# Attention by pairs of heads, rotation once per pair, and a threshold search with three candidates per round, in a decoder layer on one core

## The chip, the core and the metric

The program is one kernel on one core of a Trainium2 chip. The metric is the device time of one execution in microseconds (us), as the median of several runs. Engines: TensorE (PE) multiplies matrices out of SBUF into PSUM banks; VectorE (DVE), ScalarE (ACT) and GpSimd (POOL) work on tiles; SyncE (SP) issues DMAs. Each engine runs its own list of instructions in order, and they meet at semaphores.

## The reference, cut to what matters

One decoder layer over 16 batches of 256 tokens of width 512, all in fp32:

```
x = x + attn(layernorm(x))                    # 16 heads of 128, causal; keys = values = x W_lat + b
x = x + xattn(layernorm(x), ctx, token ids)   # 16 heads of 128, plus 64 rotary dimensions per head
x = x + ffn(layernorm(x))                     # a shared expert and 7 routed ones
# xattn: q_c = q W_dq; q_nope = q_c W_uq; q_rope = rope(q_c W_qr); k_rope = rope(kv_c W_kr)
#   scores = (q_nope k_nope + q_rope k_rope) * scale, where 0 <= id - key <= 8, else -1e30; softmax; out W_o
#   rope(x) = [x1 cos - x2 sin, x1 sin + x2 cos] on the halves x1, x2 of the 64
# ffn: aff = sigmoid(x gate_w + bias); each token has its two best experts;
#   each expert keeps the 4096/7 tokens of highest aff among those that chose it
```

## The kernel before

Five blocks run one after the other, each with its own tiles: `self_attention` (tile names begin with `a_`), the weight setup of the cross-attention (`bw_`), the loop of `cross_attention` (`b_`), `shared_and_route` (`s_`) and the routed experts (`e_`). A block ends when its last DMA has landed.

**Products.** fp32 is carried as two parts, a high one that ACT copies (`_hi`) and a low one that DVE or POOL subtracts (`_lo`). `product` does one fp32 product as three matmuls: hi by hi, hi by lo and lo by hi (L93, L94, L95). So each PSUM result is emptied twice before it can be multiplied again: by ACT, then by DVE.

**Self-attention.** A loop over 16 batches (`Fori`) holds 16 heads written out. For each head PE does `query`, `probs_t` (transposes of the probabilities of this head into `t_ps`), `scores` of the next head into `s_ps`, `projected` of the head before (6 matmuls of 512 columns into the two `o_ps` banks) and `mixed` (probabilities times keys into `y_ps`; causality makes it 256 columns with the first 128 keys and 128 columns with the others). Between `scores` and `probs_t` of a head lies its softmax: DVE `masked`, ACT `exps` (two exponentials), DVE `normalize`. The pair of ACT and DVE then empties `t_ps` into `pt` and `y_ps` into `y`.

**Cross-attention.** The same shape, with `query` in two parts of 5 matmuls each: `qa_ps` holds the part without rotation, `qr_ps` the rotary part twice over (the weight `wr` has 128 columns per head, two copies of 64), which DVE multiplies by a table `qtrig` that has cosines above and sines below (`rotated`, L984). ACT copies the high part (L880), POOL subtracts the low part (`query` of POOL, L1112). The keys `kr` have a matching form, so that `scores` takes 6 matmuls per 128 rows: 3 with `q` and `kt`, 3 with `qr` and `kr`. PE's order for one head is

```
scores(unit, h + 1)
probs_t(unit, h)
query(unit, h + 2, h + 2)
if h >= 1:
    projected(unit, h - 1)
mixed(unit, h)
```

At the end of a batch stands the **border**: the last two heads of this batch, mixed with the transposed LayerNorm, keys and first queries of the next one (`norm_t`, `latent`, `query_latent`, `rotated_keys`, `latent_rows`). POOL also makes the next mask (`make_mask`, L1100 to L1106) and splits the next context (`context`, L1085), one piece at a head.

**Search.** An expert's threshold is found bit by bit: 30 rounds, three in each of 10 "searching" batches of the shared feed-forward. In a round DVE compares all scores with one candidate per expert (L1553), sums over tokens (L1555), PE adds over partitions, and DVE sets the bit (L1561 to L1567). Behind the 10 batches a chain of DVE steps makes the slots, POOL scatters tokens to `xg` (64 indirect DMAs, L1661) and 6 plain batches follow. The experts' block starts when the scatter and the last store have landed.

## Time and profile before

| what | value |
|---|---|
| median of 3 runs | 3339.75 us (3337.65 to 3340.09) |
| profiled execution | 3328.25 us, span 3326.4 us, mean granted clock 0.963 |
| busy share of the span | PE 93%, DVE 64%, ACT 48%, POOL 17% |
| matmuls, DVE, ACT, POOL instructions | 22252, 7109, 4443, 606 |

The rows that follow later come from the profiled execution, which is 11.5 us below the median of the runs. A busy share is an average over the whole span, so it doesn't say which engine sets the pace of a stage; the stages' windows do.

### The profile page before, as it was taken

The numbers are of one execution on the slowest core, as the hardware profiler recorded it, in microseconds if no ns is written. First come the engines' busy times: TensorE is split into PE (matmuls) and PEld (weight loads), VectorE is DVE, ScalarE is ACT, GpSimd is POOL, SyncE is SP. The second block draws the span as 40 slices with busy tenths as digits, with TensorE's granted clock in tenths as the row PEclk, the third lists the DMA queues.
The fourth block names the chain that finished last, engine by engine and source line by source line (L and its number), as shares of the span: only waits on it lengthen the run. The fifth ranks groups of instructions, "written<-read, shape, count | busy, mean of one in ns | idle before, by whom it ended". The sixth has DMA issues, their size and how long they took to land. (4 is left out here: it accounts for less than half of the span.)

```text
span 3326.4 us, 64821 instructions
## 1 busy us (share of the span) xinstructions
PE 3102.9 (93%) x22252; PEld 2908.0 (87%) x22252; DVE 2132.9 (64%) x7109; ACT 1585.6 (48%) x4443; POOL 559.5 (17%) x606
## 2 busy tenths in 40 slices
PE   5999999999999994999999999999999997898498
PEld 5999999999999993999999999999999996786497
DVE  5666666666666664677777777777777775676133
ACT  4544545545454553555454545455555544342254
POOL 1000000000000000222222222222222221003566
PEclk8999999999999997999999999999999998598799
DMA  3000000000000005000000000000000003312466
GB/s 130 20 19 19 19 19 25 32 19 19 19 19 19 19 19 169 1 25 25 25 25 25 25 25 25 7 18 25 25 25 25 25 25 116 125 44 82 149 156 155
DMA packets 86431, 148.77 MB, mean 45 GB/s; under 512 B 9934, under 2 KB 23630, under 8 KB 85888
## 3 DMA queue, kind: packets, MB, share of 16 engines
q1 hardware_dynamic: 76240, 131.46, 11.3%
q0 software_dynamic: 10160, 16.93, 2.4%
q8 instruction: 15, 0.25, 0.0%
q14 instruction: 16, 0.13, 0.0%
HBM read 96.96 MB, written 60.70 MB: 47 GB/s over the span
## 5 line engine op out<-in xcount | busy, mean ns | idle before, releaser
L1112 POOL TENSOR_TENSOR b_qr_lo<-b_tq,b_qr_hi 128x256 fp32r<-128x256 f32 x258 | 190.1, 737 | 1105.7 <-ACT b_qr_hi L880 1105.7
L894 ACT ACTIVATE b_pt_hi<-b_t_ps 128x512 fp32r<-128x512 f32 x256 | 153.3, 599 | 322.0 <-PE b_t_ps L1213 321.1
L996 DVE CUSTOM_DVE_ANT_0 b_pr<-b_s_ps,b_mask 128x256 f32<-128x256 f32 x514 | 197.7, 422 | 157.0 <-PE b_s_ps L95 150.6
L888 ACT ACTIVATE b_pr<-b_pr,b_top 128x256 f32<-128x256 f32 x514 | 257.5, 502 | 7.5 <-DVE b_top L996 6.2
L320 ACT ACTIVATE a_pr<-a_pr,a_top 128x128 f32<-128x128 f32 x257 | 103.4, 402 | 291.2 <-DVE a_top L406 291.2
L486 POOL TENSOR_TENSOR a_res<-a_res,a_bp 128x512 f32<-128x512 f32 x32 | 40.8, 1299 | 1112.2 <-DMA a_res<-in_x 1112.2
L988 DVE TENSOR_TENSOR b_q_lo<-b_qa_ps,b_q_hi 128x256 fp32r<-128x256 f32 x258 | 109.5, 424 | 158.1 <-ACT b_q_hi L882 158.1
L1007 DVE TENSOR_SCALAR b_pr<-b_pr,b_rinv 128x256 f32<-128x256 f32 x514 | 203.7, 438 | 9.1
L898 ACT ACTIVATE b_z_hi<-b_z_ps 128x256 fp32r<-128x256 f32 x256 | 98.6, 385 | 230.3 <-PE b_z_ps L95 228.7
L95 PE MATMUL a_o_ps<-a_wp_hi,a_y_lo 128*128 128x512 f32 x512 | 202.6, 396 | 0.0
L95 PE MATMUL b_o_ps<-b_wvo_hi,b_z_lo 128*128 128x512 f32 x512 | 201.7, 394 | 0.0
L93 PE MATMUL a_o_ps<-a_wp_hi,a_y_hi 128*128 128x512 f32 x512 | 201.6, 394 | 0.0
L94 PE MATMUL a_o_ps<-a_wp_lo,a_y_hi 128*128 128x512 f32 x512 | 201.3, 393 | 0.0
L94 PE MATMUL b_o_ps<-b_wvo_lo,b_z_hi 128*128 128x512 f32 x512 | 200.8, 392 | 0.0
L93 PE MATMUL b_o_ps<-b_wvo_hi,b_z_hi 128*128 128x512 f32 x512 | 200.3, 391 | 0.0
L93 PE MATMUL a_s_ps<-a_kt_hi,a_q_hi 128*128 128x128 f32 (+1 forms) x514 | 164.6, 320 | 14.9 <-DVE a_wp_lo L249 14.9
L1012 DVE TENSOR_TENSOR b_pt_lo<-b_t_ps,b_pt_hi 128x512 fp32r<-128x512 f32 x256 | 174.5, 682 | 0.9
L93 PE MATMUL b_s_ps<-b_kt_hi,b_q_hi 128*128 128x256 f32 x514 | 148.4, 289 | 14.1 <-DVE b_kr_lo L976 7.7
L93 PE MATMUL b_z_ps<-b_pt_hi,b_kn_hi 128*128 128x256 f32 x512 | 146.1, 285 | 11.5 <-DVE b_pt_lo L1012 11.5
L93 PE MATMUL a_q_ps<-a_xt_hi,a_wd_hi 128*128 128x256 f32 x516 | 153.4, 297 | 2.4 <-issue 2.4
L1213 PE MATMUL b_t_ps<-b_ident,b_pr 128*128 128x128 f32 x1024 | 153.7, 273 | 0.2 <-DVE b_pr L1007 0.2
L93 PE MATMUL a_x_ps<-a_xt_hi,a_wd_hi 128*128 128x256 f32 x516 | 151.1, 293 | 0.0
(366 smaller groups left out, 11621.3 us busy)
## 6 DMA issues: line engine op xcount, KB each, us to landing
e_xin<-xg SPq DMA_DIRECT2D x8, 1300.0 KB, 9.9
xg<-s_zeros SPq DMA_DIRECT2D x7, 1300.0 KB, 15.9
a_xin<-in_x SPq DMA_DIRECT2D x17, 512.0 KB, 3.5
b_xin<-x SPq DMA_DIRECT2D x17, 512.0 KB, 3.6
b_ctr<-in_ctx_t SPq DMA_DIRECT2D x17, 512.0 KB, 4.5
a_res<-in_x SPq DMA_DIRECT2D x16, 512.0 KB, 4.3
x<-a_res SPq DMA_DIRECT2D x16, 512.0 KB, 2.7
b_res<-x SPq DMA_DIRECT2D x16, 512.0 KB, 5.5
```

The source lines that it names most:

```text
L93: pe.matmul(out, lhs[0], rhs[0], start=first, stop=False)
L94: pe.matmul(out, lhs[0], rhs[1], start=False, stop=False)
L95: return pe.matmul(out, lhs[1], rhs[0], start=False, stop=last)
L320: act.activation(pr[n][:, 0:P], pr[n][:, 0:P], ACT.Exp, bias=top[n][:, 0:1], scale=-1.0, accum_out=rsum[n][:, 0:1])
L888: last = act.activation(pr[n][:, t, :], pr[n][:, t, :], ACT.Exp, bias=top[n][:, t:t + 1], scale=-1.0, accum_out=rsum[n][:, t:t + 1])
L894: act.activation(pt[0][:].rearrange("p k t -> p (k t)"), t_ps[:], ACT.Copy).then_inc(pt_hi, 1)
L988: v.tensor_tensor(q[h % 2][1][:], qa_ps[:, 0:S], q[h % 2][0][:].bitcast(F32), ALU.subtract).then_inc(qa_lo, 1)
L996: last = v.tensor_tensor_reduce(out=pr[n][:, t, :], in0=s_ps[:, t * S:(t + 1) * S], in1=mask[:, t, :], scale=-scale, scalar=3e38, op0=ALU.add,
L1007: last = v.tensor_scalar(pr[n][:, t, :], pr[n][:, t, :], rinv[n][:, t:t + 1], None, ALU.mult)
L1012: v.tensor_tensor(pt[1][:].rearrange("p k t -> p (k t)"), t_ps[:], pt[0][:].rearrange("p k t -> p (k t)").bitcast(F32), ALU.subtract).then ...
L1112: g.tensor_tensor(qr[h % 2][1][:], tq[h % 2][:], qr[h % 2][0][:].bitcast(F32), ALU.subtract).then_inc(qr_lo, 1)
L1213: last = pe.transpose(t_ps[:, at:at + P], pr[n][:, t, k * P:(k + 1) * P], ident[:])
```

## The change

**Self-attention.** Heads go in pairs (`Pair`, whose `done(j)` counts pairs where `Unit` counts heads). `pt` and `y` hold two heads side by side, `mixed` runs once per pair with twice the columns, and ACT and DVE empty `y_ps` once per pair. `projected` lags a pair behind and is split by `tiles`. The border now also holds queries 0 to 3, scores 0 to 2 and the transposes of heads 0 and 1 of the next batch; the loop opens with `mixed` of pair 0, and the prologue does the same for the first batch. The next batch's LayerNorm is cut into one piece more.

**Cross-attention.** The same pairs. One rotary product serves two heads (`wr` has 64 columns per head, so 128 columns are two heads). The rotation itself is spelled out: ACT copies `qr_ps` twice (`qp_hi`, `qplain`), POOL subtracts `qp_lo` and multiplies by the cosine, PE multiplies by a permutation matrix `swap` (`swapped`, 2 matmuls), DVE multiplies that by the sine, POOL adds, ACT copies the two halves of 64 rows into the `qr` of each head, and DVE subtracts their low parts into the other 64 rows. With the low rows stacked under the high ones, `scores` takes 2 matmuls with `qr` where it took 3. Inputs of a batch are loaded a batch earlier.

**Search.** 15 rounds of 2 bits, with three candidates per round: three comparisons, one sum over `over3` (768 elements per partition, before 224), a count of 24 columns. With three rounds per batch that is 5 searching batches and 11 plain ones.

```diff
-            def mixed(unit, h):
-                pe.wait_ge(y_lo, unit.done(h - 1))
-                pe.wait_ge(pt_lo, unit.done(h))
-                product(pe, y_ps[:, 0:S], [w[:, 0, :] for w in kn], [w[:, 0:S] for w in pt], True, False)
-                product(pe, y_ps[:, P:S], [w[:, 1, :] for w in kn], [w[:, S:PK] for w in pt], False,
-                        True).then_inc(y_mm, 1)
...
+            def mixed(pair, unit, j):
+                pe.wait_ge(y_lo, pair.done(j - 1))
+                pe.wait_ge(pt_lo, unit.done(2 * j + 1))
+                product(pe, y_ps[:], [w[:, 0, :] for w in kn],
+                        [w[:, 0:ST, :, :].rearrange("p c h q -> p (c h q)") for w in pt], True, False)
+                product(pe, y_ps[:, S:2 * S], [w[:, 1, :] for w in kn],
+                        [w[:, ST, :, :].rearrange("p h q -> p (h q)") for w in pt], False, True).then_inc(y_mm, 1)
...
-                mixed(unit, 0)
-                for h in range(1, H - 2):
-                    query(unit, h + 2, h + 2)
-                    probs_t(unit, h)
-                    scores(unit, h + 1)
-                    if h == 1:
+                mixed(pair, unit, 0)
+                for j in range(1, H // 2 - 1):
+                    a, b = 2 * j, 2 * j + 1
+                    query(unit, a + 2, a + 2)
+                    probs_t(unit, a)
+                    scores(unit, b)
+                    if j == 1:
                         pe.wait_ge(out_ready, now.done(1, SEED))
-                    projected(unit, h - 1)
-                    mixed(unit, h)
+                    projected(pair, a - 2, both)
+                    projected(pair, b - 2, both[:1])
+                    query(unit, b + 2, b + 2)
+                    probs_t(unit, b)
+                    scores(unit, a + 2)
+                    projected(pair, b - 2, both[1:])
+                    mixed(pair, unit, j)
...
+                def plain_rope(pair, j):
+                    act.wait_ge(qr_mm, pair.done(j))
+                    act.activation(qp[0][:], qr_ps[:, 0:S], ACT.Copy)
+                    act.activation(qplain[:], qr_ps[:, 0:S], ACT.Copy).then_inc(qr_out, 1)
+
+                def rope(unit, pair, j):
+                    if j:
+                        act.wait_ge(s_mm, unit.done(2 * j - 1))
+                    act.wait_ge(qr_rot, pair.done(j))
+                    for n in range(2):
+                        rows = slice(n * R, (n + 1) * R)
+                        act.activation(qr[n][rows, :], qrot[rows, :], ACT.Copy).then_inc(qr_hi, 1)
...
-                def rotated(unit, h):
-                    v.wait_ge(qr_mm, unit.done(h))
-                    v.tensor_tensor(tq[h % 2][:], qr_ps[:, 0:S], qtrig[:], ALU.mult).then_inc(qr_rot, 1)
...
+                def rotated(pair, j):
+                    v.wait_ge(swap_mm, pair.done(j))
+                    v.tensor_tensor(qsin[:], qr_ps[:, S:2 * S], ksin[:], ALU.mult).then_inc(sin_done, 1)
+
+                def rope(unit, a):
+                    for n in range(2):
+                        rows, other = slice(n * R, (n + 1) * R), slice((1 - n) * R, (2 - n) * R)
+                        v.wait_ge(qr_hi, unit.done(a + n))
+                        v.tensor_tensor(qr[n][other, :], qrot[rows, :], qr[n][rows, :].bitcast(F32),
+                                        ALU.subtract).then_inc(qr_lo, 1)
...
-                def query(unit, h):
-                    g.wait_ge(qr_hi, unit.done(h))
-                    g.tensor_tensor(qr[h % 2][1][:], tq[h % 2][:], qr[h % 2][0][:].bitcast(F32),
-                                    ALU.subtract).then_inc(qr_lo, 1)
+                def rotated(pair, j):
+                    g.wait_ge(qr_out, pair.done(j))
+                    g.tensor_tensor(qp[1][:], qplain[:], qp[0][:].bitcast(F32), ALU.subtract).then_inc(qp_lo, 1)
+                    g.tensor_tensor(qcos[:], qplain[:], kcos[:], ALU.mult).then_inc(cos_done, 1)
+                    g.wait_ge(cos_done, pair.done(j))
+                    g.wait_ge(sin_done, pair.done(j))
+                    g.tensor_tensor(qrot[:], qcos[:], qsin[:], ALU.add).then_inc(qr_rot, 1)
...
+                def rope(pair, j):
+                    pe.wait_ge(sin_done, pair.done(j - 1))
+                    from_latent(qr_ps[:, 0:S], wr, j % HP, qr_mm)
+
+                def swapped(pair, j):
+                    pe.wait_ge(qp_lo, pair.done(j))
+                    pe.matmul(qr_ps[:, S:2 * S], swap[:], qp[0][:], start=True, stop=False)
+                    pe.matmul(qr_ps[:, S:2 * S], swap[:], qp[1][:], start=False, stop=True).then_inc(swap_mm, 1)
...
-                        product(pe, s_ps[:, t * S:(t + 1) * S], [w[:, rows] for w in q[n]], [w[:] for w in kt], True,
-                                False)
-                        last = product(pe, s_ps[:, t * S:(t + 1) * S], [w[:, rows] for w in qr[n]], [w[:] for w in kr],
-                                       False, True)
+                        bank = s_ps[:, t * S:(t + 1) * S]
+                        product(pe, bank, [w[:, n, rows] for w in q], [w[:] for w in kt], True, False)
+                        pe.matmul(bank, qr[n][:, rows], kr[0][:], start=False, stop=False)
+                        last = pe.matmul(bank, qr[n][:, rows], kr[1][:], start=False, stop=True)
...
-                        last = product(pe, z_ps[:, 0:S], [w[:, k, :] for w in kn], [w[:, k, :] for w in pt], k == 0,
-                                       k == ST - 1)
+                        last = product(pe, z_ps[:], [w[:, k, :] for w in kn],
+                                       [w[:, k, :, :].rearrange("p h t -> p (h t)") for w in pt], k == 0, k == ST - 1)
...
-                    for h in range(H - 2):
-                        scores(unit, h + 1)
-                        probs_t(unit, h)
-                        query(unit, h + 2, h + 2)
...
+                    for j in range(1, HP - 1):
+                        a, b = 2 * j, 2 * j + 1
+                        rope(pair, j + 1)
+                        scores(unit, pair, b)
+                        probs_t(unit, a)
+                        query(pair, j + 1, 0)
+                        query(pair, j + 1, 1)
+                        swapped(pair, j + 1)
...
+                        projected(pair, a - 2, both)
+                        projected(pair, b - 2, both[:1])
+                        probs_t(unit, b)
+                        projected(pair, b - 2, both[1:])
+                        scores(unit, pair, a + 2)
+                        mixed(pair, unit, j)
                     norm_t(nxt, 0)
-                    latent(nxt, unit, H)
-                    scores(unit, H - 1)
+                    scores(unit, pair, H - 1)
+                    latent(nxt, pair, HP)
...
+                    query(pair, HP, 0)
+                    swapped(pair, HP)
+                    query(pair, HP, 1)
+                    mixed(pair, unit, HP - 1)
+                    rope(pair, HP + 1)
                     pe.wait_ge(kr_lo, nxt.done(1, 1))
-                    scores(unit, H)
...
+                    scores(unit, pair, H)
+                    projected(pair, H - 2, both)
+                    swapped(pair, HP + 1)
+                    scores(unit, pair, H + 1)
                     latent_rows(nxt)
+                    probs_t(unit, H)
+                    query(pair, HP + 1, 0)
+                    query(pair, HP + 1, 1)
+                    projected(pair, H - 1, both)
+                    probs_t(unit, H + 1)
+                    scores(unit, pair, H + 2)
+                    pe.wait_ge(kn_ready, nxt.done(1, 1))
+                    mixed(pair, unit, HP)
...
-    STEPS, LINKS = 30, 5
-    PER = 3
-    SEARCHED = STEPS // PER
+    BITS, DIGIT, LINKS = 30, 2, 6
+    TRIED = 2 ** DIGIT - 1
+    ROUNDS, PER = BITS // DIGIT, 3
+    SEARCHED = ROUNDS // PER
...
-                v.tensor_tensor(used(over), used(score), wide(cand[:].bitcast(F32)), ALU.is_ge).then_inc(search, 1)
+                for n in range(TRIED):
+                    last = v.tensor_tensor(used(over3[:, n, :, :]), used(score), wide(cand[:, n, :].bitcast(F32)),
+                                           ALU.is_ge)
+                last.then_inc(search, 1)
                 v.wait_ge(search, val(PER * LINKS, k * LINKS + 1 + SEED))
-                v.tensor_reduce(cnt[:, 0:E], used(over).rearrange("p t e -> p e t"), AX.X, ALU.add).then_inc(counted, 1)
+                v.tensor_reduce(cnt3[:], over3[:].rearrange("p k t e -> p k e t"), AX.X, ALU.add).then_inc(counted, 1)
...
-                v.scalar_tensor_tensor(add[:], count_ps[:, 0:EP], CAP - 0.5, bit[:], ALU.is_gt, ALU.mult).then_inc(
-                    search, 1)
+                v.scalar_tensor_tensor(passed[:].rearrange("p k e -> p (k e)"), count_ps[:, 0:TRIED * EP], CAP - 0.5,
+                                       bits[:].rearrange("p k e -> p (k e)"), ALU.is_gt, ALU.mult).then_inc(search, 1)
                 v.wait_ge(search, at_link(2))
+                v.tensor_reduce(add[:], passed[:].rearrange("p k e -> p e k"), AX.X, ALU.max).then_inc(search, 1)
+                v.tensor_scalar(bits[:], bits[:], DIGIT, None, ALU.logical_shift_right).then_inc(search, 1)
+                v.wait_ge(search, at_link(4))
                 v.tensor_tensor(thr[:], thr[:], add[:], ALU.bitwise_or).then_inc(search, 1)
```

How the instructions of PE stand in the loop of the cross-attention before, from the second half of `mixed` of one head into the scores of the next (`b_z_ps` is mixed, `b_s_ps` scores; a row is one instruction, with the tiles that it writes and reads and the shape):

```order
L93 MATMUL b_z_ps<-b_pt_hi,b_kn_hi 128x256
L94 MATMUL b_z_ps<-b_pt_lo,b_kn_hi 128x256
L95 MATMUL b_z_ps<-b_pt_hi,b_kn_lo 128x256
L1196 REGISTER_ALU
L93 MATMUL b_s_ps<-b_kt_hi,b_q_hi 128x256
L94 MATMUL b_s_ps<-b_kt_lo,b_q_hi 128x256
L95 MATMUL b_s_ps<-b_kt_hi,b_q_lo 128x256
L93 MATMUL b_s_ps<-b_kr_hi,b_qr_hi 128x256
L94 MATMUL b_s_ps<-b_kr_lo,b_qr_hi 128x256
L95 MATMUL b_s_ps<-b_kr_hi,b_qr_lo 128x256
```

And now, from the second half of one head's scores into `mixed` of the pair:

```order
L103 MATMUL b_s_ps<-b_kt_hi,b_q_hi 128x256
L104 MATMUL b_s_ps<-b_kt_lo,b_q_hi 128x256
L105 MATMUL b_s_ps<-b_kt_hi,b_q_lo 128x256
L1378 MATMUL b_s_ps<-b_kr_hi,b_qr 128x256
L1379 MATMUL b_s_ps<-b_kr_lo,b_qr 128x256
L103 MATMUL b_z_ps<-b_pt_hi,b_kn_hi 128x512
L104 MATMUL b_z_ps<-b_pt_lo,b_kn_hi 128x512
L105 MATMUL b_z_ps<-b_pt_hi,b_kn_lo 128x512
```

The rotary part of 128 score rows lost one of its three matmuls, and `mixed` moves 512 columns at a time, once for two heads.

POOL's rows in the same loop before, for two heads (`b_mask_next` rows are pieces of the next mask):

```order
L1100 TENSOR_SCALAR b_mask_next<-b_ids,b_seg_b 128x256
L1111 REGISTER_ALU
L1112 TENSOR_TENSOR b_qr_lo<-b_tq,b_qr_hi 128x256
L1100 TENSOR_SCALAR b_mask_next<-b_ids,b_seg_b 128x256
L1111 REGISTER_ALU
L1112 TENSOR_TENSOR b_qr_lo<-b_tq,b_qr_hi 128x256
L1102 ISA
L1103 TENSOR_TENSOR b_mask_next<-b_mask_next 128x256
```

And now, for one pair and the pieces behind it:

```order
L1258 TENSOR_SCALAR b_mask_next<-b_ids,b_seg_b 128x256
L1269 REGISTER_ALU
L1270 TENSOR_TENSOR b_qp_lo<-b_qplain,b_qp_hi 128x256
L1271 TENSOR_TENSOR b_qcos<-b_qplain,b_kcos 128x256
L1274 TENSOR_TENSOR b_qrot<-b_qcos,b_qsin 128x256
L1258 TENSOR_SCALAR b_mask_next<-b_ids,b_seg_b 128x256
L1260 ISA
L1261 TENSOR_TENSOR b_mask_next<-b_mask_next 128x256
```

One subtraction per head became three operations per pair, of which the third waits for DVE's product with the sine; the mask pieces, one behind each head before, now come two in a row behind each pair.

DVE's rows for one round of the search, before:

```order
L1553 TENSOR_TENSOR s_over<-s_score,s_cand 128x32x7
L1554 REGISTER_ALU
L1555 TENSOR_REDUCE s_cnt<-s_over 128x7
L1541 ISA
L1543 TENSOR_TENSOR s_gate<-s_ps_up,s_sil 128x256
L1560 ISA
L1561 SCALAR_TENSOR_TENSOR s_add<-s_ps_count,s_bit 128x8
L1563 REGISTER_ALU
L1564 TENSOR_TENSOR s_thr<-s_thr,s_add 128x8
L1565 TENSOR_SCALAR s_bit<-s_bit 128x8
L1566 REGISTER_ALU
L1567 TENSOR_TENSOR s_cand<-s_thr,s_bit 128x8
```

And now, from the sum over the three comparisons (`s_over` x3) to the next candidates:

```order
L1771 TENSOR_REDUCE s_cnt<-s_over 128x24
L1754 ISA
L1756 TENSOR_TENSOR s_gate<-s_ps_up,s_sil 128x256
L1776 ISA
L1777 SCALAR_TENSOR_TENSOR s_passed<-s_ps_count,s_bits 128x24
L1779 REGISTER_ALU
L1780 TENSOR_REDUCE s_add<-s_passed 128x8
L1781 TENSOR_SCALAR s_bits<-s_bits 128x24
L1782 REGISTER_ALU
L1783 TENSOR_TENSOR s_thr<-s_thr,s_add 128x8
L1784 REGISTER_ALU
L1785 TENSOR_TENSOR s_cand<-s_bits,s_thr 128x24
```

The place of the round among the other rows (`s_gate` between the sum and the count) is as before; the round has one more small reduction.

## Rows read from the trace of the kernel before

**Rows 1.** Windows: stretch, length, busy us (instructions) of PE, PEld, DVE, ACT, POOL, PEclk, DMA.

```profile
13.70:1257.20 1243.50, 1217.18 (x8886) 1141.84 (x8886) 790.73 (x2963) 620.60 (x1890) 50.31 (x34) 0.99 0.07 25
1319.40:2792.30 1472.90, 1441.50 (x10678) 1367.66 (x10678) 1048.30 (x3333) 738.01 (x2191) 327.49 (x436) 1.00 0.06 23
2800.00:2905.00 105.00, 75.31 (x396) 74.25 (x397) 69.05 (x248) 41.77 (x50) 0.00 (x0) 0.55 0.53 186
2905.00:3014.70 109.70, 106.59 (x738) 94.89 (x737) 81.97 (x254) 47.89 (x79) 0.00 (x0) 0.98 0.11 43
3046.90:3098.20 51.30, 49.23 (x334) 42.16 (x332) 22.06 (x42) 18.18 (x35) 39.10 (x41) 1.00 0.40 147
```

**Rows 2.** Timeline of PE, `mixed` of one head in self-attention: start, length, instruction.

```profile
606.42 0.40 PE L95 MATMUL a_o_ps<-a_wp_hi,a_y_lo 128*128 128x512 f32 x1
606.65 0.28 PE L93 MATMUL a_y_ps<-a_pt_hi,a_kn_hi 128*128 128x256 f32 x1
607.18 0.28 PE L95 MATMUL a_y_ps<-a_pt_hi,a_kn_lo 128*128 128x128 f32 x1
607.29 0.34 PE L93 MATMUL a_x_ps<-a_xt_hi,a_wd_hi 128*128 128x256 f32 x1
```

**Rows 3.** Timeline of PE, from one head's transposes to the next in cross-attention.

```profile
1904.30 0.60 PE L1213 MATMUL b_t_ps<-b_ident,b_pr 128*128 128x128 f32 x4
1904.86 0.28 PE L94 MATMUL b_qr_ps<-b_qc_lo,b_wr_hi 128*128 128x256 f32 x1
1909.31 0.28 PE L95 MATMUL b_s_ps<-b_kr_hi,b_qr_lo 128*128 128x256 f32 x1
1909.43 0.60 PE L1213 MATMUL b_t_ps<-b_ident,b_pr 128*128 128x128 f32 x4
```

**Rows 4.** Timeline of PE, first instruction of two successive borders in cross-attention.

```profile
1954.21 0.49 PE L1145 MATMUL b_x_ps<-b_ident,b_xin 128*128 128x128 f32 x3
2045.01 0.49 PE L1145 MATMUL b_x_ps<-b_ident,b_xin 128*128 128x128 f32 x3
```

**Rows 5.** Waits of PE: who waited for what, us in total, times, longest.

```profile
PE a_s_ps L93 <- DVE a_wp_lo L249: 14.9, 1, 14.9
```

**Rows 6.** Timeline of POOL, DVE and ACT in cross-attention, softmax and its neighbours.

```profile
1907.06 0.73 POOL L1112 TENSOR_TENSOR b_qr_lo<-b_tq,b_qr_hi 128x256 fp32r<-128x256 f32 x1 [3.93 <-ACT b_qr_hi L880]
1907.62 0.15 DVE L1004 RECIPROCAL b_rinv<-b_rsum 128x2 f32<-128x2 f32 x1
1907.75 0.61 POOL L1103 TENSOR_TENSOR b_mask_next<-b_mask_next 128x256 bf16<-128x256 bf16 x1
1907.81 0.97 DVE L1007 TENSOR_SCALAR b_pr<-b_pr,b_rinv 128x256 f32<-128x256 f32 x2
1909.79 0.42 DVE L996 CUSTOM_DVE_ANT_0 b_pr<-b_s_ps,b_mask 128x256 f32<-128x256 f32 x1 [0.67 <-PE b_s_ps L95]
1910.60 0.51 ACT L888 ACTIVATE b_pr<-b_pr,b_top 128x256 f32<-128x256 f32 x1
1911.51 0.19 ACT L888 ACTIVATION_READ_ACCUMULATOR b_pr<-b_pr,b_top 128x1 f32 x1
1978.08 0.62 DVE L1007 TENSOR_SCALAR b_pr<-b_pr,b_rinv 128x256 f32<-128x256 f32 x2
```

**Rows 7.** One line of DVE in cross-attention, two SBUF inputs: durations (ns, min/median/max).

```profile
L972 DVE TENSOR_TENSOR b_pr<-b_pr x17: 427/854/854, 1330.3 to 2783.6; 128x256 f32<-128x256 f32 x17
```

**Rows 8.** Timeline of DVE, one round of the search.

```profile
2925.13 0.16 DVE L1561 SCALAR_TENSOR_TENSOR s_add<-s_ps_count,s_bit 128x8 int32<-128x8 f32 x1
2925.81 0.39 DVE L1553 TENSOR_TENSOR s_over<-s_score,s_cand 128x224 f32<-128x224 f32 x1
2926.24 0.61 DVE L1555 TENSOR_REDUCE s_cnt<-s_over 128x7 f32<-128x224 f32 x1
```

**Rows 9.** Timeline of POOL and SP, last scatter and first DMA of the experts' block.

```profile
3120.58 0.97 POOL L1661 DMA_INDIRECT xg<-s_xn,s_slot_at  x1 [0.30 <-issue]
3131.75 0.36 SPq L1806 DMA_DIRECT2D e_ident<-in_ident  x1
```

More of the change, by code:

```diff
@@ L444, in _ @@
-                query(unit, 2, 2)
-                normalize(unit, 1)
-                mixed(unit, 0)
-                for h in range(1, H - 2):
-                    query(unit, h + 2, h + 2)
-                    probs_t(unit, h)
-                    masked(unit, h + 1)
-                    if h == NORM_AT:
-                        next_norm = norm(nxt)
-                    if 0 <= h - NORM_AT < LayerNorm.PIECES:
-                        last = next_norm.piece(h - NORM_AT)
-                    normalize(unit, h + 1)
-                    mixed(unit, h)
+                unit, pair, now, nxt = Unit(val), Pair(val), Batch(val, 0), Batch(val, 1)
@@ L565, in _ @@
             latent_rows(first)
+            scores(unit, 1)
+            probs_t(unit, 0)
             pe.wait_ge(*lo_done[DC + 2])
             pe.wait_ge(*lo_done[DC + 4])
+            both = list(range(ST))
+            query(unit, 2, 2)
+            probs_t(unit, 1)
+            query(unit, 3, 3)
+            scores(unit, 2)
             with pe.Fori(0, B) as i:
                 val = Values(pe, i)
-                unit, now, nxt = Unit(val), Batch(val, 0), Batch(val, 1)
-                scores(unit, 1)
@@ L584, in _ @@
                 pe.wait_ge(q_lo, unit.done(H - 1))
                 transposed_norm(nxt)
+                scores(unit, H - 1)
                 probs_t(unit, H - 2)
-                scores(unit, H - 1)
-                projected(unit, H - 3)
-                mixed(unit, H - 2)
+                projected(pair, H - 4, both)
                 latent(nxt)
+                query(unit, H, 0)
                 probs_t(unit, H - 1)
-                query(unit, H, 0)
-                projected(unit, H - 2)
@@ L594, in _ @@
-                mixed(unit, H - 1)
+                projected(pair, H - 3, both)
+                mixed(pair, unit, H // 2 - 1)
                 pe.wait_ge(k_lo, nxt.done(1, 1))
@@ L1232, in _ @@
+                both = list(range(ST))
+                first, unit, pair = Batch(Values(pe), 0), Unit(Values(pe)), Pair(Values(pe))
+                pe.wait_ge(swap_ready, 1)
                 norm_t(first, 0)
                 norm_t(first, 1)
-                latent(first, unit, 0)
-                query_latent(first, unit, 0)
+                latent(first, pair, 0)
+                query_latent(first, pair, 0)
                 rotated_keys(first)
                 pe.wait_ge(qc_lo, 1)
-                query(unit, 0, 0)
@@ L1239, in _ @@
-                query(unit, 1, 1)
-                pe.wait_ge(kr_lo, 1)
-                scores(unit, 0)
-                latent_rows(first)
+                rope(pair, 0)
+                query(pair, 0, 0)
+                swapped(pair, 0)
+                query(pair, 0, 1)
+                latent_rows(first)
+                rope(pair, 1)
+                pe.wait_ge(kr_lo, 1)
+                scores(unit, pair, 0)
+                scores(unit, pair, 1)
+                swapped(pair, 1)
+                query(pair, 1, 0)
```

535 lines of the change are left out of this document (332 added, 203 removed).

## Prediction

> **What bounds the kernel now.** I read the windows first: does one engine fill each stage? In the self-attention PE is busy 1217 of 1243.5 us and in the cross-attention 1441 of 1473, both at a granted clock of 0.99 to 1.00 (the 2.4 GHz level), while DVE is at 64% and 71% [rows 1]. So there a saving counts only as PE time, and a slower neighbour counts only where PE comes to wait for it. The searching stretch is also full of PE work (106.6 of 109.7), with DVE at 82 [rows 1]: there DVE has 25% to give before it takes over. Then I read PE's timeline for the price of each kind of matmul, then the chain DVE, ACT, DVE of one softmax beside it, because that decides whether PE finds its next operand ready.
>
> Prices on PE. A matmul of 512 columns takes 0.23 (606.42 to 606.65), one of 128 columns 0.11 (607.18 to 607.29), and the whole `mixed` of a head in self-attention 0.64 [rows 2]. A head of cross-attention takes 5.13 from transposes to transposes; the four transposes and the slower start behind them cost 0.44 more than one matmul's 0.12 [rows 3]. The head has 28 matmuls of 256 columns (10 query, 12 scores, 6 mixed) and 6 of 512, so one of 256 is (5.13 - 0.44 - 6 x 0.23) / 28 = 0.118, and that leaves no wait inside a head.
>
> **Self-attention.** Per pair, `mixed` now costs 2 x 0.64 = 1.28 and then 3 x 0.23 + 3 x 0.118 = 1.04, for the same products: a 128-column matmul costs almost as much as one of 256 [rows 2, 3], so joining two of them halves that part. Eight pairs give -1.9 us per batch. What it may give back: `mixed` of a pair now stands behind the transposes of its second head with only one score product and one `projected` tile between (about 1.5 us), where ACT and DVE need about as much to empty `t_ps`. I take 0.06 per pair, 0.5 per batch (bounds: nothing, and 0.3 per pair). Net -1.4 in 15 intervals is -20.5. In the first one, scores 1 and the transposes of head 0 move ahead of PE's wait of 14.9 us for the weights `wp` [rows 5]; with head 1's softmax behind them that hides between 1.2 (the matmuls) and 4.6 us (its softmax too); I take 4. The last iteration prepares a batch that doesn't exist, as before, but more of it: two queries (24 x 0.118), two scores, two sets of transposes, 5.0 us, and about 1.3 of waits among them: +6.3. Sum: **-18** (-28 to +13).
>
> The Trainium skill says otherwise (TensorE: Matmul & The Clock Gate, section Back-to-back issue gap): a lone matmul's gap is N/2.4 + 2.5 ns, 56 ns at 128 columns, which would leave the joining worth 0.015 per pair. The 0.11 above doesn't agree at 128 columns, so the row decides; the rule comes back as a rival.
>
> **Cross-attention, a pair.** Query has 20 small matmuls now and then 10, with 5 rotary ones and 2 for the swap; scores go from 24 to 20; `mixed` goes from 12 x 0.118 to 6 x 0.23, which is the same time. So 37 x 0.118 + 18 x 0.23 + 2 x 0.44 = 9.4 against 2 x 5.13 = 10.26: -0.86 if PE never waits.
>
> Does it wait? First chain, the softmax of a pair's first head. From its last score matmul to DVE's mask 0.48 (1909.31 to 1909.79) [rows 3, 6]; mask to first exponential 0.81; both exponentials 1.10 (1910.60 to 1911.70); reciprocal 0.19; normalizing 0.62 (1978.08) [rows 6]; back to PE some 0.15 (my estimate, a third of the 0.48): 3.35. On PE `mixed` (1.38), the rotary product (0.59), the other head's scores (1.18) and the last matmul's own 0.12 lie between: 3.27. So the transposes come 0.1 late. If POOL works at the same time the normalizing takes 0.97 (1907.81, with POOL in its mask piece from 1907.75) [rows 6], and they come 0.45 late.
>
> Second chain, the rotation, all new. From the last rotary matmul: ACT about 0.4 + two copies of 0.4 = 1.2; POOL two operations of 0.73 [rows 6], so `qp_lo` is there at 1.9 and the cosine product at 2.7; PE reaches `swapped` at 2.9 to 3.1, behind scores, transposes and query; DVE 0.48 + 0.43 = 4.0; POOL's sum 0.75 = 4.8; ACT's two halves 0.8 = 5.6; DVE's two low parts end at 6.05 if they take 0.43 each, or at 6.95 if they take 0.85. Both lengths are in one line of DVE that has two SBUF inputs like them: 427 ns at least, 854 in most loops [rows 7]. With 0.15 back to PE: 6.2 or 7.1. The scores that need it stand at 6.47 by PE's own work: 0.27 of slack, or 0.63 late. POOL goes on with mask or context pieces right behind its sum in six of eight pairs, so collisions will be there, but a piece need not cover both subtractions. I take 0.2 of waits per pair in all, 9.6 (bounds 9.4 and 10.2).
>
> The Trainium skill has the same contention as a rule (GPSIMD Engine Reference, section 1, Specifications): GpSimd shares its SBUF interfaces with VectorE and contends with DVE instructions that have two SBUF inputs. By the rule alone all low parts run at the longer price while POOL works, and a pair would be near 10.0; the trace agrees that such a line has two lengths, 427 and 854 ns.
>
> DVE has room: it is busy for 7.3 of a pair's 10.26 now [rows 1]; against six short subtractions and products (0.42 each) stand a product with the sine, two of twice the length and two low parts of 0.43 to 0.85, so 7.4 to 8.3 of 9.6.
>
> **Cross-attention, a batch.** Border to border is 90.80 now [rows 4]. Twelve heads of 5.13 are 61.6, so the border takes 29.2. Its two pairs also lose 0.86 each: 27.5 with the waits as they are. By count of matmuls some 2.6 of the border are waits; the new order puts more products between a softmax and its transposes, so I take half of them away: 26.3. Batch: 6 x 9.6 + 26.3 = 83.9, -6.9; times 16 is -110. The last iteration again prepares more (17 small matmuls instead of 10, two scores, two transposes, one `mixed`, about 5.3, and 0.9 waits): +6.2. A longer prologue, with the rotation chain uncovered twice: +3. Sum **-101** (-141 to -25).
>
> **Search.** A round now takes 0.68 from the count to the next candidate's comparison (2925.13 to 2925.81), 0.39 for that and 0.61 for the sum [rows 8]. After: 0.85 with one more small reduction; three comparisons, 1.1; the sum over 768 elements instead of 224, unknown: 1.34 if it grows as the comparison's 0.39 would, 2.09 if as the sum's 0.61; I take 1.6. A round is 3.55, three are 10.65. DVE's other work per batch is 82/10 - 3 x 1.65 = 3.25 [rows 1], so 13.9 if nothing waits; PE's count comes back over two handovers, half a microsecond each round where only `s_gate` covers it: 15.4. Five such batches (77) and five more plain ones (51.3) take the place of the 109.7 [rows 1]: the last addition moves from 3098.2 to 3116.8. Now the stage ends with the scatter, 11.2 from its last issue to the next block (3120.58 to 3131.75) [rows 9]; it starts 30 us earlier and no longer ends the stage. With at most 11.2 behind the last addition the block ends near 3128: **-4** (-14 at 13.9 per batch).
>
> Bound on the other side: PE has only 10 us of work in those 15 us, and in the gating stretch, where PE worked 75 of 105 us, the granted clock was 0.55 [rows 1], the 1.2 GHz level for most of it. At that level a batch takes 20 and more: +21.
>
> **Sum.** 3328.25 - 18 - 101 - 4 = 3205 for an execution like the profiled one. The median stands 11.5 above it, so **3217**.
>
> **Rivals.**
> A: PE never waits. Self -1.9 per batch, cross 81.4 per batch, search -12: -180, **3160**. For it: no wait inside a head now. Against: both chains above are within 0.3 of their slots, on either side.
> B: the pairs wait. Normalizing at 0.97 and low parts at 0.85, a pair at 10.0, border at 27.5: batch 87.5, cross -44; self -10; search -4: -58, **3282**. For it: POOL has three operations per pair where it had two, and in a row.
> C, slower: the rotation chain is a ring through five engines with one `qr` per head. If PE waits 0.96 more in each of 16 x 8 pairs than I take, the whole 123 is gone; that is a chain of 7.5. It could be so if POOL's sum queued behind mask pieces of 1 us each, or if ACT's halves queued behind the context. **3340 to 3400**.
> D: the rule for gaps holds and joining columns gives nothing: self +8, **3243**.
> E: the search doesn't pay, since the clock falls: +21, **3242**.
>
> **Chances.** The forecast with D and E (3195 to 3245): 0.55. A: 0.12. B (3245 to 3295): 0.25. C: 0.08, of which 0.06 slower. The measurement tells a change from none at about 0.2%, 6.7 us. Faster 0.92, same 0.02, slower 0.06. Range 3168 to 3284: it leaves out the lower half of A, the tail of B, and C.
>
> **What would show it.** In the profile after: `mixed` of a pair in self-attention 1.04; a pair of cross-attention 9.6 and a batch 83.9 with 16 alike; PE's waits of the loop naming `b_pr` (transposes) with about 0.1 each and `b_qr` with less; DVE's low parts at 0.43 in some and 0.85 in other pairs; searched batches of 15.4 and the clock above 0.9 there. I am wrong if waits for `b_qr` are above 0.5 each, if the first window's PE time doesn't fall, or if the sum over 768 elements is outside 1.34 to 2.09.

## The result, and the profile after

The changed kernel takes 3301.07 us (median of 4 runs, 3296.13 to 3304.89) against 3339.92 for the one before: ratio 0.9893, 95% interval 0.9879 to 0.9907. It is 39 us faster, where 123 were forecast and 56 were the least that the range allowed. The profiled execution took 3304.89 us, 23 less than that of the kernel before; of the 39, 15 are the distance of the two profiled executions from their medians, and the stages can only tell of the 23.

Where the 23 are, stage by stage, from the start of one block to the start of the next: self-attention and the weight setup -0.6, cross-attention loop -17.7 (17.2 of it from the first transposes to the end: 1455.7 us, 1472.9 before [rows 1]), shared block -6.5, experts +1.5. The windows, with the columns of [rows 1]:

```profile
13.90:1257.20 1243.30, 1199.71 (x8160) 1077.05 (x8160) 802.95 (x2853) 591.60 (x1775) 49.69 (x34) 0.99 0.07 25
1318.80:2774.50 1455.70, 1387.63 (x9060) 1220.43 (x9060) 1144.45 (x3225) 800.11 (x2207) 420.02 (x568) 1.00 0.07 24
2890.00:2976.50 86.50, 61.88 (x372) 54.08 (x371) 73.56 (x195) 23.64 (x39) 0.00 (x0) 0.86 0.08 31
```

PE's matmuls did fall as counted: 726 fewer in the self-attention, 1618 fewer in the cross-attention. Its busy time fell by less than the prices of these matmuls come to, from 1217 to 1200 us and from 1441 to 1388 (0.86 per pair alone would be 110 in the cross-attention). And PE is no longer full there: 95% of the window where it was 98%. The borders of two batches, to be read against [rows 4]:

```profile
1943.48 0.60 PE L1308 MATMUL b_x_ps<-b_ident,b_xin 128*128 128x128 f32 x4
2032.52 0.60 PE L1308 MATMUL b_x_ps<-b_ident,b_xin 128*128 128x128 f32 x4
```

89.04 us lie between them, 89.2 on average, where 90.80 were and 83.9 were forecast. The waits of PE in the whole run (us, times, longest) name what came in:

```profile
PE b_t_ps L1389 <- DVE b_pr L1137: 39.4, 95, 1.3
PE a_t_ps L593 <- DVE a_pr L448: 25.6, 16, 7.7
PE b_o_ps L103 <- DVE b_z_lo L1147: 15.3, 15, 1.2
```

Before, the first of the three came to 0.2 us in all, and the other two were not in the list. The scores' wait for the rotated query (`b_qr`), the ring that the prediction feared most, is not in it.

**A turn of a loop.** The wait for `b_z_lo` comes once per batch. DVE's timeline at the end of a pass of its loop (the last product of a softmax, then the first instruction of the next pass):

```profile
1971.32 0.62 DVE L1137 TENSOR_SCALAR b_pr<-b_pr,b_rinv 128x256 f32<-128x256 f32 x2
1974.33 0.69 DVE L1147 TENSOR_TENSOR b_z_lo<-b_z_ps,b_z_hi 128x512 fp32r<-128x512 f32 x1 [2.39 <-issue]
```

ACT had `z_hi` ready at 1971.56, and DVE still started at 1974.33: 2.4 us in which it waits for nothing that the profile shows (`issue` in its row). The kernel before, at the same place:

```profile
1973.85 1.28 DVE L1074 TENSOR_TENSOR b_res<-b_o_ps,b_res 128x512 f32<-128x512 f32 x2
1975.04 0.42 DVE L996 CUSTOM_DVE_ANT_0 b_pr<-b_s_ps,b_mask 128x256 f32<-128x256 f32 x1
```

There the second of the two additions ends and the next pass begins within 0.1 us. The records of DVE's sequencer, which the page leaves out, say the same: from the compare-and-branch at the loop's end to the next instruction of the sequencer 0.30 to 0.35 us before and 2.8 to 3.25 us after, in 15 of 15 turns. All other loops of either kernel, on any engine, turn in 0.1 to 0.4 us. A second row of DVE's waits, again with nothing that it waits for, is new too: it comes once per pass, ten instructions behind the first,

```profile
DVE b_qsin L1108 <- issue: 7.4, 15, 0.6
```

and so is a count on the page. One of the two DMA queues that bring instructions moved 16 packets before; in the changed kernel (packets, MB, share):

```profile
q14 instruction: 95, 0.77, 0.1%
```

**The second softmax.** DVE, POOL and PE in one pair of the cross-attention (the normalizing of the pair's first head, the product with the sine, the normalizing of the second head, POOL's sum, PE's transposes):

```profile
1993.42 0.62 DVE L1137 TENSOR_SCALAR b_pr<-b_pr,b_rinv 128x256 f32<-128x256 f32 x2
1996.28 0.42 DVE L1108 TENSOR_TENSOR b_qsin<-b_qr_ps,b_ksin 128x256 f32<-128x256 f32 x1
1996.81 1.55 DVE L1137 TENSOR_SCALAR b_pr<-b_pr,b_rinv 128x256 f32<-128x256 f32 x2
1996.85 0.74 POOL L1274 TENSOR_TENSOR b_qrot<-b_qcos,b_qsin 128x256 f32<-128x256 f32 x1 [1.21 <-DVE b_qsin L1108]
1998.51 0.63 PE L1389 MATMUL b_t_ps<-b_ident,b_pr 128*128 128x128 f32 x4 [0.20 <-DVE b_pr L1137]
```

The two `L1137` rows are the same work: 0.62 us alone, 1.55 us when POOL's sum starts with it and a piece of the mask follows on POOL. (With the sum alone beside it, it takes 1.18; with two pieces of the context behind the sum, 1.68.) POOL starts then because the product with the sine (1996.28) stands just ahead of it on DVE and is what POOL's sum waits for. In the loop PE's transposes of the second heads then wait up to 0.33 us.

**The self-attention.** The same encounter, once per batch: DVE's normalizing without POOL, POOL's bias addition, DVE's normalizing beside it.

```profile
663.12 0.35 DVE L448 TENSOR_SCALAR a_pr<-a_pr,a_rinv 128x256 f32<-128x256 f32 x1
666.69 2.52 POOL L541 TENSOR_TENSOR a_res<-a_res,a_bp 128x512 f32<-128x512 f32 x2 [72.37 <-DMA a_res<-in_x]
667.99 1.37 DVE L448 TENSOR_SCALAR a_pr<-a_pr,a_rinv 128x256 f32<-128x256 f32 x1
```

0.35 becomes 1.37, and PE waits 1.2 us. This happens in 15 of 16 batches; before, POOL's addition lengthened a normalizing in the first batch only.

### The profile page after: what moved, and what is told of

Same layout as the page of the kernel before. It is cut to its first block and busy times, and to the rows that moved or that the text cites. A ratio compares the mean times of both kernels' runs of the same rounds, so it can differ in the third digit from the quotient of the medians.

```text
span 3303.1 us, 60483 instructions
## 1 busy us (share of the span) xinstructions
PE 3040.0 (92%) x19878; PEld 2701.4 (82%) x19878; DVE 2249.4 (68%) x6847; ACT 1609.4 (49%) x4336; POOL 651.5 (20%) x738
## 5 line engine op out<-in xcount | busy, mean ns | idle before, releaser
L1270 POOL TENSOR_TENSOR b_qp_lo<-b_qplain,b_qp_hi 128x256 fp32r<-128x256 f32 x130 | 95.2, 732 | 829.5 <-ACT b_qplain L968 829.5
L1137 DVE TENSOR_SCALAR b_pr<-b_pr,b_rinv 128x256 f32<-128x256 f32 x518 | 252.1, 528 | 9.1
L103 PE MATMUL b_o_ps<-b_wvo_hi,b_z_hi 128*128 128x512 f32 x512 | 212.3, 415 | 15.3 <-DVE b_z_lo L1147 15.3
L1389 PEld LDWEIGHTS b_t_ps<-b_ident,b_pr 128*128 128x128 f32 x1032 | 111.5, 140 | 101.6 <-issue 92.5
L429 DVE SCALAR_TENSOR_TENSOR a_q_lo<-a_x_ps,a_bd,a_q_hi 128x256 fp32r<-128x256 f32 x130 | 62.9, 484 | 141.6 <-ACT a_q_hi L333 141.6
L976 ACT ACTIVATE b_qr<-b_qrot 64x256 fp32r<-64x256 f32 x260 | 108.0, 415 | 101.2 <-POOL b_qrot L1274 98.0
L103 PE MATMUL a_q_ps<-a_xt_hi,a_wd_hi 128*128 128x256 f32 x520 | 146.3, 281 | 10.1 <-issue 10.1
L445 DVE RECIPROCAL a_rinv<-a_rsum 128x2 f32<-128x2 f32 x259 | 42.7, 165 | 161.0 <-ACT a_pr L341 161.0
```

Source lines behind the costliest of these rows:

```text
L103: pe.matmul(out, lhs[0], rhs[0], start=first, stop=False)
L976: act.activation(qr[n][rows, :], qrot[rows, :], ACT.Copy).then_inc(qr_hi, 1)
L1137: last = v.tensor_scalar(pr[n][:, t, :], pr[n][:, t, :], rinv[n][:, t:t + 1], None, ALU.mult)
L1270: g.tensor_tensor(qp[1][:], qplain[:], qp[0][:].bitcast(F32), ALU.subtract).then_inc(qp_lo, 1)
L1389: last = pe.transpose(t_ps[:, at:at + P], pr[n][:, t, k * P:(k + 1) * P], ident[:])
```

## The experiments

In this section "the shifted kernel" is `pad`, the changed kernel with DVE's loop moved. Where a stage's trace is quoted, only that stage's edit touches it. Each ratio is to the kernel before, timed beside the run in question; its median was 3333 to 3340 us in the different sessions, so a difference between the medians of two changed kernels is good to some 7 us.

**The three parts alone.** Each is the kernel before with one function of the changed one.

> The kernel before with the self-attention of the changed one alone. The forecast's term was -18 us. The trace of the changed kernel says that this stage ends where it ended before (1257.2 in both): batches of 74.9 instead of 75.5, a first interval longer by 1.7 and a tail longer by 6.7 eat each other. If the stages add up, this kernel takes what the one before takes, within 5 us; if the self-attention gains but the later stages lost it (rival), it is 10 to 20 us faster.

Measured: 3334.45 us, ratio 0.9996 (0.9981 to 1.0012). No gain, as the stages of the changed kernel's trace said.

> The kernel before with the cross-attention of the changed one alone. Theory 'turn': in the changed kernel DVE takes 3.1 us from the end of a pass of its cross-attention loop to the start of the next (0.3 before), because of where the loop lies in DVE's list of instructions; here it starts 22 instructions earlier in that list, so the turn should be 0.3, the wait for b_z_lo should be gone, batches should take about 87.1 and the whole should be 17 + 31 = 48 us faster than before. Theory 'work' (the turn is long because DVE's last step waits for ACT's exponentials): 3.1 us and 89.2 per batch here too, 17 us faster.

Measured: 3281.18 us, ratio 0.9841 (0.9823 to 0.9859), 53 us faster, batches of 86.5, and DVE turns in 0.30 us. This part alone is faster than all three together: with the self-attention of before, DVE's list ahead of the loop is 22 instructions shorter. It speaks for the turn, but other things differ too.

> The kernel before with the search of the changed one alone. By the trace of the changed kernel five searched batches of 15.2 us and five more plain ones of 10.2 end 7 us earlier than before: 5 to 9 us faster. Rival: with this search PE's clock falls more when the stage follows the old cross-attention: 0 to 15 us slower.

Measured: 3325.79 us, ratio 0.9976 (0.9965 to 0.9986), 8 us faster. The first theory holds.

**The place of the loop.**

```diff
                 v.wait_ge(seg_float, 1)
+                for _ in range(48):
+                    v.wait_ge(seg_float, 1)
```

> The changed kernel with 48 waits more (24 instructions, all on a value long reached) in DVE's list ahead of its cross-attention loop; the loop itself is unchanged. Theory 'turn': the turn falls from 3.1 to 0.3 us, PE's wait for b_z_lo (1.0 per batch) goes and the wait behind it for b_pr (1.4) falls to the 0.3 of the other pairs, so a batch takes about 87.1 and the whole is 30 us faster than the changed kernel (about 3270). Theory 'work': nothing changes (3301).

Measured: 3269.81 us, ratio to the kernel before 0.9813 (0.9795 to 0.9831): 31 us faster than the changed kernel, by 48 waits that do nothing (two of them make one instruction of the compiled list, so the loop moves by 24). DVE turns in 0.28 us, a batch takes 86.5, PE's wait for `b_z_lo` is gone, and the one for `b_pr` fell from 95 times with 1.3 at most to

```profile
PE b_t_ps L1391 <- DVE b_pr L1139: 20.9, 80, 0.3
```

DVE's second gap is gone as well, and the instruction queue is back at

```profile
q14 instruction: 19, 0.16, 0.0%
```

So some five packets of instructions per turn were fetched in the changed kernel that the shifted one doesn't fetch. The loop's stage is 39 us shorter (1416.3 against 1455.7 in the two traces); the waits take 2.4 us ahead of it; the medians show 31 and the ratios 27 for the whole.

The same edit on the kernel before, with 92 waits, so that its loop comes to lie where the changed kernel's lies:

> The kernel before, its work and order unchanged, with 92 waits more (46 instructions, all on a value long reached) in DVE's list ahead of its cross-attention loop, which puts the loop where the changed kernel has it (instructions 438 to 706 instead of 392 to 660). Theory 'turn' (place in the list): DVE's turn goes from 0.3 to 3.1 us here too, and the batch of the cross-attention from 90.8 to between 92 and 93.5: 16 to 42 us slower than before. Rival (a property of the changed kernel's instructions): nothing changes.

Measured: 3414.81 us, ratio 1.0241 (1.0216 to 1.0267): 82 us slower, twice the upper bound. DVE's waits in the loop now have the turn, 2.6 us each time where it was 0.2 (0.4 at most),

```profile
DVE b_pr L998 <- issue: 38.4, 15, 2.7
```

the second gap, which its list before didn't have,

```profile
DVE b_pt_lo L1014 <- issue: 16.3, 15, 1.3
```

and PE's wait at the border, 0.7 at most before, carries it on:

```profile
PE b_z_ps L93 <- DVE b_pt_lo L1014: 69.1, 16, 4.7
```

A batch takes 95.5 us, and the instruction queue moved 92 packets. So the theory holds for a kernel that has none of the change, and its size was underrated: it left out the second gap, 1.1 us per pass here, and this one comes ahead of what PE's `mixed` waits for.

A shift by a whole block of 256 instructions (512 waits in the same place):

> The changed kernel with 512 waits (256 instructions) ahead of DVE's loop, which then starts at instruction 693 instead of 437. Theory 'turn' in the form that the Trainium skill suggests (instructions come in blocks of 256, and the loop is slow only where it reaches into three of them): a shift by a whole block changes nothing, the turn is 3 us again and a batch 89.2. Rival (any shift helps, or only the distance to the start counts): turn 0.3 and 86.5 as with the shift by 24. The 256 instructions themselves cost some 10 us ahead of the loop.

Measured, in a single execution: 3328.66 us, turns of 2.8 to 3.3 us, batches of 89.1, 96 packets in the instruction queue, and DVE's wait is back:

```profile
DVE b_z_lo L1149 <- issue: 38.9, 15, 2.9
```

The start of the loop came 26 us later, since DVE spends that time on the added instructions (10 were expected) ahead of the first LayerNorm; in the batches, the shift by 256 cured nothing of what the shift by 24 had cured. All places seen, counted in the compiled list (the runs not named here start at 461 or 466 like `pad` and `pad_add`, or at 392, and turn as those):

```
kernel          first to last instruction of DVE's loop   turn (us)
before                392 to 660                            0.30
only_self             414 to 682                            0.30
only_cross            415 to 684                            0.30
changed               437 to 706                            2.8 to 3.25
before_shift          438 to 706                            3.5
pad                   461 to 730                            0.28
pad_add               466 to 751                            0.28
pad_page              693 to 962                            2.8 to 3.3
```

The second gap gives the place of a block's limit. Counted in the traces, the instruction that comes late is number 447 in the changed kernel and in `before_shift`, and 703 in `pad_page`, which is 447 + 256. With limits at 447, 703 and 959, each of the slow loops lies in three blocks and each of the fast ones in two.

**POOL beside the normalizing, cross-attention.** In `pad_add` DVE does the rotation's sum itself and POOL's pieces wait for the second head:

```diff
                     v.tensor_tensor(qsin[:], qr_ps[:, S:2 * S], ksin[:], ALU.mult).then_inc(sin_done, 1)
+                    v.wait_ge(cos_done, pair.done(j))
+                    v.wait_ge(sin_done, pair.done(j))
+                    v.tensor_tensor(qrot[:], qcos[:], qsin[:], ALU.add).then_inc(qr_rot, 1)
...
-                    g.tensor_tensor(qrot[:], qcos[:], qsin[:], ALU.add).then_inc(qr_rot, 1)
...
+                        if j < HP:
+                            hold(g, p_norm, unit.done(2 * j + 1), g_step)
```

> The shifted changed kernel with the sum of the rotation moved from POOL to DVE, right behind the product with the sine, and POOL's mask and context pieces held back until the second head of the pair is normalized. Theory 'POOL beside normalize': normalize of the second head takes 0.62 instead of 1.2 to 1.5 us, PE's waits for b_pr of 0.25 to 0.5 go, a pair takes 9.55 instead of 9.92: about 35 us faster than pad (3235). Rival 'chain' (DVE's queue is what is late): with 0.4 more on DVE the wait stays, 3265 to 3280.

Measured: 3250.71 us, ratio to before 0.9737 (0.9708 to 0.9767), 19 us faster than the shifted kernel; the stage shows 1.4 per batch, 22. DVE's sum and the normalizing behind it:

```profile
2067.36 0.42 DVE L1113 TENSOR_TENSOR b_qrot<-b_qcos,b_qsin 128x256 f32<-128x256 f32 x1
2067.90 0.62 DVE L1142 TENSOR_SCALAR b_pr<-b_pr,b_rinv 128x256 f32<-128x256 f32 x2
```

It takes 0.62, as the theory has it, and in spite of more work on DVE PE's wait for it falls to a third. The run doesn't tell what the moved sum did and what the held pieces. PE's waits in that stage:

```profile
PE b_z_ps L103 <- DVE b_pt_lo L1147: 7.6, 32, 0.2
PE b_t_ps L1394 <- DVE b_pr L1142: 6.8, 32, 0.2
```

But the gain is half of what was expected, since `mixed` now waits in its place: a pair takes 9.73 instead of 9.92, and where POOL splits the context beside DVE's low parts (the last two pairs of a batch) it is 9.95.

The other way round, DVE's product with the sine behind the normalizing (`pad_order`):

```diff
-                        rotated(pair, j + 1)
                         normalize(unit, b)
+                        rotated(pair, j + 1)
                         query(pair, j + 1)
```

> The shifted changed kernel with DVE's product with the sine moved behind normalize of the second head in the loop of the cross-attention. Theory 'POOL beside normalize': that normalize takes 0.62 and its wait goes, but the rotation starts 0.6 later, so DVE's low parts and pt_lo behind them are late instead and mixed waits 0.3 to 0.6: a pair of 9.8 to 10.2, within 15 us of pad either way. Rival (the order itself costs, POOL's sum costs nothing): 20 us or more slower.

Measured: 3307.2 us, ratio to before 0.9921 (0.9896 to 0.9947), 37 us slower than the shifted kernel: outside what the theory allowed, and what the rival said. PE's waits:

```profile
PE b_z_ps L103 <- DVE b_pt_lo L1144: 25.1, 65, 0.9
PE b_s_ps L103 <- DVE b_qr L1116: 8.7, 33, 0.9
PE b_t_ps L1391 <- DVE b_pr L1139: 7.2, 32, 0.3
```

The rival's first half holds, the order itself costs. Its second half, that POOL's sum costs nothing, doesn't: the normalizing of the second head takes 0.62 in the loop, and the wait for it falls to a third here too (20.9 to 7.2). What was underrated is that the rotation, 0.6 us later, costs 0.4 of every pair, mostly in `mixed`. That the scores now wait for `b_qr` fits the 0.27 us of slack that the prediction gave its second chain.

**POOL beside the normalizing, self-attention, and the prologue** (`pad_bias_first`):

```diff
-                for t in range(ST):
-                    last = g.tensor_tensor(res[:, t, :], res[:, t, :], bp[:], ALU.add)
+                for n in range(2 * ST):
+                    t, cols = n // 2, slice(n % 2 * S, (n % 2 + 1) * S)
+                    g.wait_ge(pt_lo, unit.done(6 + n))
+                    last = g.tensor_tensor(res[:, t, cols], res[:, t, cols], bp[:, cols], ALU.add)
...
-            exps(unit, 1)
             split(3 + DC, len(pieces))
+            exps(unit, 1)
...
-            masked(unit, 1)
             split(3 + DC, len(pieces))
+            masked(unit, 1)
             normalize(unit, 1)
```

> The shifted changed kernel (pad) with two edits in the self-attention: POOL adds the bias in four quarters, each behind pt_lo of the heads 6 to 9, where DVE reads PSUM next, and in the prologue ACT and DVE split the last weights ahead of head 1's softmax. Theory 'POOL beside normalize': PE's wait of 1.2 us per batch for a_pr goes, a batch takes 73.9 instead of 75.1, the first interval 93 to 95 instead of 96.8: about 21 us faster than pad (3249). Rival (the wait comes from the new order, POOL only picks the place): it moves to another head, 0 to 8 us faster.

Measured: 3243.57 us, ratio to before 0.9726 (0.9696 to 0.9756), 26 us faster than the shifted kernel. The two edits act in different stretches. Batches take 73.5 to 73.7 in all 15 intervals, 75.1 in the shifted kernel, and the first one 92.7 instead of 96.8. The wait per batch is gone and didn't move.

**All four edits.**

> The changed kernel with all four edits: DVE's loop shifted by 24 instructions, the sum of the rotation on DVE with POOL's pieces held back, POOL's bias in quarters in the self-attention, and the prologue's split first. If the three causes (place of the loop, POOL beside normalize in the cross-attention, POOL beside normalize in the self-attention) are separate, their gains add: 3301 - 31 - 19 - 26 = 3225, 110 us below the kernel before, with self batches of 73.5 and cross batches of 85.1. Rival (DVE or PE becomes full and one gain eats another): above 3235.

Measured: 3223.95 us (median of 5), ratio to the kernel before 0.9653 (0.9636 to 0.967). The gains add to within a microsecond, closer than such differences are good for; the self-attention's batches take 73.6 and the cross-attention's 85.1, as forecast. This is the fastest version, 77 us below the changed kernel and 7 above the forecast.

## Why the prediction was wrong

**What bounds.** Right: PE had no waits inside a head, its matmuls fell as counted, and the waits that came in were lost. None of the three signs by which the prediction would call itself wrong came about; they watched `b_qr`, the first window's PE time and the sum over 768 elements, and the losses came elsewhere.

**Self-attention, -18 forecast, 0 in the trace.** `mixed` of a pair costs 1.12, not 1.04 (why, no run shows); the tail gave back 6.3, as forecast. Two steps failed. "I take 0.06 per pair, 0.5 per batch" looked only at the emptying of `t_ps`. It missed POOL's bias, 2.5 us once per batch, which fell between two normalizings in the old order and meets one in the new: PE waits 1.2 us per batch, and the edit that takes the meeting away makes a batch 1.5 shorter. A batch gained 0.6 where 1.4 were forecast. And the first interval, -4 forecast, gave next to nothing. It is 1.7 longer in these two executions, but the same self-attention takes 97.2 to 98.9 in four traces with the old order and 96.1 to 98.8 in six with the new one, 0.7 less on average. The work that I moved ahead of PE's wait for `wp` also moved ahead of what that wait is for. POOL's split, DVE's normalizing of head 0 beside it, and ACT, of the changed kernel:

```profile
36.66 4.80 POOL L268 TENSOR_TENSOR a_wp_lo<-a_raw,a_wp_hi 128x2048 fp32r<-128x2048 f32 x1 [11.90 <-ACT a_wp_hi L308]
37.69 3.85 DVE L447 TENSOR_SCALAR a_pr<-a_pr,a_rinv 128x128 f32<-128x128 f32 x1
43.41 0.40 ACT L339 ACTIVATE a_pr<-a_pr,a_top 128x128 f32<-128x128 f32 x1 [5.42 <-DVE a_top L438]
44.30 3.69 ACT L308 ACTIVATE a_wp_hi<-a_raw 128x2048 fp32r<-128x2048 f32 x2
```

ACT's last high part of `wp` stands behind the exponentials of head 1, these behind DVE's mask, and this behind a normalizing that POOL stretches to 3.85 us. (It did so before too, but ACT's split didn't stand behind it.) Before, ACT split at

```profile
36.17 3.71 ACT L289 ACTIVATE a_wp_hi<-a_raw 128x2048 fp32r<-128x2048 f32 x2
```

With the split put first again the first interval takes 92.5 to 92.7 us (`pad_bias_first`, `all`).

**Cross-attention, -101 forecast, -17 in the trace.** The two chains that I walked were sized right: the transposes of the first head come 0.08 to 0.15 late (0.1 forecast), and the scores never waited for `b_qr` in the loop. The step that failed is "I take 0.2 of waits per pair in all". I put the long normalizing (0.97) into the first head's chain only, as a possibility, and walked the second head's not at all; there it is the rule, and the cause is in the change: the sine's product ahead of it releases POOL. A pair is 9.92 in the shifted kernel (9.6 forecast), so 0.5 of waits where 0.2 were taken, and the border 27.0 (26.3): 2.6 per batch, 42 us. Most of the rest, 89.2 against 86.5 per batch and 39 us in the stage, is the turn of DVE's loop, for which the sum had no term at all. No view that I read showed it, since every loop of the kernel before turns in 0.3 us.

**Search, -4 forecast, -6.5 in the trace, -8 alone.** Right, by its steps: the sum over 768 elements,

```profile
L1771 DVE TENSOR_REDUCE s_cnt<-s_over 128x24 f32<-128x768 f32 x15 | 23.5, 1565 | 0.5
```

took 1.57 us (1.6 taken, between 1.34 and 2.09), a searched batch 14.5 and 15.9 in turn, 15.2 on average (15.4). The granted clock fell to 0.86 there, not to the 1.2 GHz level; rival E didn't come about.

**Rivals.** B had the pair right (10.0 against 9.9), in part by luck: of its two causes the long normalizing came about, at the other head, but DVE's low parts took 0.42 to 0.53 us in every pair, never 0.85. With the turn, the time came out 19 us above B and beyond the range. A is out, and so is C: the time is below the kernel before's. D, the rule for single gaps, is out: with POOL and the prologue out of the way the self-attention gains 1.9 per batch.

## What to carry to other kernels

Where a change takes slack out of an in-order engine's queue, walk every softmax (or other short chain) of the loop, not the first one alone, and look at what each instruction releases on a neighbour that shares SBUF with it: an instruction that wakes POOL right ahead of DVE work that can't afford POOL costs that work's wait. Here it paid to do POOL's follow-up on DVE and hold POOL's other pieces back (19 us), and moving the waking instruction behind that work lost more than it saved (37 us). Then check the turn of each loop in the trace of the new kernel: a gap in front of a loop's first instruction that waits for nothing, with many more packets in an instruction queue than before, is worth a shift by a few dozen empty instructions before anything else is tried. And when three parts come together, time each alone: here one part alone beat the sum, which pointed at something that belongs to none of them.

## What the runs showed of the hardware

A loop of 269 or 270 instructions on DVE turns in 0.3 us or in 3 us by where it lies in the instruction list, with the same instructions in it; a shift by 24 cures it, one by 256 doesn't, and a shift by 46 brings it to a kernel that was free of it, at a price of 82 us. Where it turns slowly, an instruction queue moves 92 to 96 packets, 16 to 19 elsewhere, and DVE stands still a second time, at an instruction whose number is the same in two kernels and 256 more in the third. The Trainium skill (Runtime: NRT & Kernel Launch, section Instruction fetch mechanics) says that instructions are fetched in blocks of 256, that two blocks are held, and that a taken branch to a block that isn't held stalls until it is fetched. The runs agree, by the packets, the second gap and the places above. By that rule a loop of 269 fits into two blocks from most places and lies in three from about one in twenty. A loop of less than 256 instructions wasn't tried in a bad place.

POOL's operations slow DVE's normalizing, which reads and writes SBUF alone, from 0.62 to as much as 1.68 us, while POOL's own durations stay (its sum takes 0.72 to 0.75 with and without the normalizing beside it). The Trainium skill (GPSIMD Engine Reference, section 1, Specifications) says that GpSimd and VectorE share their SBUF interfaces and contend when a DVE instruction has two SBUF inputs or runs in a two-port mode. The normalizing has one SBUF input, so by this rule it would have to run in such a mode. Its times would fit: 128 more columns cost it 0.06 us (0.29 to 0.35, in the self-attention), where 256 more cost a subtraction of two tensors 0.26 (0.42 to 0.68). No run here tests which mode it runs in.
